# A state-space layer with routed experts on eight cores: bound steps, check, last pair and store rearranged, and a norm output written by ScalarE

## The edit

Six things are rearranged. The two bound_u steps of VectorE move from behind t_direct to ahead of uB_far. check_own moves from behind pair 5 of the experts to the end of the front, and check_decays from behind pair 6 to ahead of it. ScalarE writes h2_hi, ahead of h2, in place of VectorE. The second half of the last pair's down products goes to bank 0, and VectorE may begin on the first half when that is done. The final product and the store are one operation each. The idle PE products (WARM) change in number, and SyncE and GpSimd have no branch hint.

```diff
@@ -68,8 +68,8 @@
 FRONT_POOL = ["ones", "eps", "minus_one", "ident0", "ident", "center0", "center", "A_neg", "uz", "one_cb", "sign0", "sign", "size0", "size", "gates",
               "scaled0", "scaled1", "zuC", "p0", "p1"]
 MID_PE = ["xc", "var", "x2", "logits"]
-MID_ACT = ["sq", "lnv", "rstd", "h", "x2", "explog"]
-MID_DVE = ["xs", "h_hi", "h_lo", "combine"]
+MID_ACT = ["sq", "lnv", "rstd", "h_hi", "h", "x2", "explog"]
+MID_DVE = ["xs", "h_lo", "combine"]
 ROUTER_STEPS = 24
 
 ALL_PE = ["xc", "var", "in0", "conv1", "res", "pre", "rows"]
@@ -111,7 +111,7 @@
         return [buffer[:, int(end - w):int(end)] for w, end in zip(widths, ends)]
 
     x_all, mask_all = dram("x", [P, PADDED]), dram("mask", [P, PADDED])
-    out = nc.dram_tensor("out", [OWN, DM], F32, kind="ExternalOutput").ap().rearrange("(s p) d -> s p d", p=P)
+    out = nc.dram_tensor("out", [OWN, DM], F32, kind="ExternalOutput").ap().rearrange("(s p) d -> p s d", p=P)
 
     with ctx:
 
@@ -245,7 +245,7 @@
         router = sem("router")
         g_ps, u_ps, sg_ready, raw_ready = sem("g_ps"), sem("u_ps"), sem("sg_ready"), sem("raw_ready")
         down_ps, weighed_ready, routed_ready, acc_ready = sem("down_ps"), sem("weighed_ready"), sem("routed_ready"), sem("acc_ready")
-        unrouted_ready, summed, all_summed = sem("unrouted_ready"), sem("summed"), sem("all_summed")
+        unrouted_ready, summed, all_summed, last_half = sem("unrouted_ready"), sem("summed"), sem("all_summed"), sem("last_half")
         out_ready, out_done = sem("out_ready"), sem("out_done")
 
         ACT_LOADS = [(cvec[:, 0:2], "cvec"), (w_mod01, "w_mod01")]
@@ -262,6 +262,10 @@
         def unit(q):
             return 2 * q
 
+        def down_bank(q, i):
+
+            return bank[0] if q == PAIRS - 1 and i == 1 else ps_down[(q - 1) % DOWN]
+
         def flat(ap):
             return ap.rearrange("p m l -> p (m l)")
 
@@ -275,7 +279,7 @@
         def start_run(engine, r):
 
             if r == 1:
-                engine.wait_ge(out_done, SUB * 16)
+                engine.wait_ge(out_done, 16)
             else:
                 engine.wait_ge(run_done, r - 1)
 
@@ -284,7 +288,9 @@
             name = engine.engine.name
             engine.wait_ge(flag_ready, 1)
             failed = engine.value_load(flag[0:1, 0:1])
-            engine.br_cond(failed == 0, on_true=f"end_{name}", on_false=f"general_{name}").branch_hint(ahead)
+            over = engine.br_cond(failed == 0, on_true=f"end_{name}", on_false=f"general_{name}")
+            if ahead is not None:
+                over.branch_hint(ahead)
             with nc.body(f"general_{name}", valid_engines=[engine.engine]):
                 for r in range(1, CHUNKS + 1):
                     run(r)
@@ -299,9 +305,8 @@
                     sp.dma_start(dst[:], sources[name]).then_inc(done, 16)
 
                 def store(t):
-                    for s in range(SUB):
-                        sp.wait_ge(out_ready, t * SUB + s + 1)
-                        sp.dma_start(out[s], out_sb[:, s]).then_inc(out_done, 16)
+                    sp.wait_ge(out_ready, t + 1)
+                    sp.dma_start(out, out_sb[:]).then_inc(out_done, 16)
 
                 def run(r):
                     start_run(sp, r)
@@ -310,7 +315,7 @@
                     sp.dma_start(mask[:], mask_all[:, at:at + TOK]).then_inc(all_in, 16)
                     if r == CHUNKS:
                         store(1)
-                        sp.wait_ge(out_done, 2 * SUB * 16)
+                        sp.wait_ge(out_done, 32)
 
                 at = (CHUNKS - 1) * VALID
                 sp.dma_start(x[:, COLS[FAR]], x_all[:, at:at + OWN]).then_inc(x_in[FAR], 16)
@@ -323,10 +328,9 @@
                 load(w_gate, "w_gate", w_big[0])
                 load(w_up, "w_up", w_big[1])
                 load(w_down, "w_down", w_big[2])
-                ahead = sp.mark_branch_hint_location()
                 store(0)
-                general_path(sp, run, ahead)
-                sp.wait_ge(out_done, SUB * 16)
+                general_path(sp, run, None)
+                sp.wait_ge(out_done, 16)
 
             @block.tensor
             def _(pe):
@@ -525,7 +529,10 @@
                         pe.wait_ge(summed, t * LAST_STEPS + 2 * SUB * (q - DOWN - WEIGHED))
                     for i in range(2):
                         for s in range(SUB):
-                            last = mm(tokens_of(ps_down[(q - 1) % DOWN], i * SUB + s), tokens_of(act_o[:, q], i * SUB + s), w_down[:, unit(q) + i])
+                            last = mm(tokens_of(down_bank(q, i), i * SUB + s), tokens_of(act_o[:, q], i * SUB + s), w_down[:, unit(q) + i])
+                        if q == PAIRS - 1 and i == 0:
+                            last.then_inc(last_half, 1)
+                            pe.wait_ge(sg_ready, (t + 1) * PAIRS)
                     last.then_inc(down_ps, 1)
 
                 def unrouted_sum(t):
@@ -559,7 +566,7 @@
                     for i in range(SUB):
                         last = mm(ps_logits[:, i * EXPERTS:(i + 1) * EXPERTS], h2[:, i * P:(i + 1) * P], w_router[:])
                     last.then_inc(mid_pe.step("logits"), 1)
-                    pe.wait_ge(mid_dve.sem, mid_dve.done("h_hi", t))
+                    pe.wait_ge(mid_act.sem, mid_act.done("h_hi", t))
                     for q in range(3):
                         gate_up(t, q)
                     unrouted_sum(t)
@@ -771,6 +778,7 @@
                     act.wait_ge(md.sem, md.done("lnv", t))
                     A(sq2[:], sq2[:], ACT.Exp, scale=-0.5).then_inc(md.step("rstd"), 1)
                     act.wait_ge(mid_dve.sem, mid_dve.done("xs", t))
+                    A(h2_hi[:], xs[:], ACT.Identity, bias=sb_).then_inc(md.step("h_hi"), 1)
                     A(h2[:], xs[:], ACT.Identity, bias=sb_).then_inc(md.step("h"), 1)
                     act.wait_ge(mid_pe.sem, mid_pe.done("x2", t))
                     if t == 0:
@@ -918,9 +926,8 @@
                 gates()
                 products()
                 low_weights()
-                ahead = pool.mark_branch_hint_location()
                 tail(0)
-                general_path(pool, run, ahead)
+                general_path(pool, run, None)
 
             @block.vector
             def _(dve):
@@ -1094,6 +1101,8 @@
                     softplus_lost(NEAR)
                     softplus_base(NEAR)
                     softplus_delta(NEAR)
+                    bound_u(check, 0)
+                    bound_u(check, 1)
                     pe_wait("B_far")
                     V.tensor_mul(uB[:, :, SCANNED[FAR]], u[:, :, SCANNED[FAR]], both(ps_Bfar[:, 0:LENGTH[FAR]], LENGTH[FAR])).then_inc(
                         front_dve.step("uB_far"), 1)
@@ -1103,8 +1112,6 @@
                         V.tensor_mul(d_zero[:, :, at:at + LENGTH[part]], delta[:, :, SCANNED[part]], uB[:, :, SCANNED[part]]).then_inc(
                             front_dve.step(f"d_{PART[part]}"), 1)
                     V.tensor_mul(t_direct[:], delta[:, :, OWN_COLS], uzS[:]).then_inc(front_dve.step("t_direct"), 1)
-                    bound_u(check, 0)
-                    bound_u(check, 1)
                     own_wait("d_near")
                     for m in range(TILES):
                         act_wait(f"a_near{m}")
@@ -1120,6 +1127,7 @@
                     pool_wait("gates")
                     V.reciprocal(inv_gb, gb_bounded).then_inc(front_dve.step("inv_gb"), 1)
                     check_pairs(check)
+                    check_own(check)
 
                 class Router:
 
@@ -1233,10 +1241,13 @@
 
                 def weigh(t, q):
 
-                    dve.wait_ge(down_ps, t * (PAIRS - 1) + q)
                     if q == WEIGHED + 1:
                         dve.wait_ge(unrouted_ready, t + 1)
                     for i in range(2):
+                        if q == PAIRS - 1 and i == 0:
+                            dve.wait_ge(last_half, t + 1)
+                        else:
+                            dve.wait_ge(down_ps, t * (PAIRS - 1) + q)
                         for s in range(SUB):
                             at = (2 * (q - 1 - WEIGHED) + i) * SUB + s
                             if at == 4 * SUB:
@@ -1245,7 +1256,7 @@
                                 dve.wait_ge(summed, t * LAST_STEPS + at - SUB + 1)
                             cols, e = slice((i * SUB + s) * DM, (i * SUB + s + 1) * DM), 2 * (q - 1) + i
                             part = so_far[:, s * DM:(s + 1) * DM]
-                            V.scalar_tensor_tensor(part, ps_down[(q - 1) % DOWN][:, cols], combs[:, s, e:e + 1], part, ALU.mult, ALU.add).then_inc(
+                            V.scalar_tensor_tensor(part, down_bank(q, i)[:, cols], combs[:, s, e:e + 1], part, ALU.mult, ALU.add).then_inc(
                                 summed, 1)
 
                 def add_routed(t):
@@ -1260,8 +1271,7 @@
                     dve.wait_ge(mid_act.sem, mid_act.done("rstd", t))
```

(15 more changed lines are left out.)

## The program it belongs to

```python
h = layernorm(x) * (1 + ca) + sa              # x: 1 x 2048 x 128; modulation vectors from silu(c) @ wmod
x = x + ga * mamba(h)                         # inner width 256, 16 states, 4 taps, softplus step size
h = layernorm(x) * (1 + cb) + sb
scores = sigmoid(h @ router_w.T)              # 16 experts in 4 groups: best 2 groups, best 4 experts
routed = sum_e combine[:, e] * ((silu(h @ gate_w[e]) * (h @ up_w[e])) @ down_w[e])
shared = (silu(h @ sh_gate_w) * (h @ sh_up_w)) @ sh_down_w
out = x + gb * (routed + shared)
```

## Where the time went without the edit

| | before |
|---|---|
| time, median of 3 runs | 77.9 us (77.57 to 78.22) |
| profiled execution | 77.36 us |
| its span, slowest core | 75.7 us (cores 74.6 to 75.7) |
| mean granted TensorE clock by core | 0.922 to 0.967 |
| PE busy | 64.0 us (85%) |
| VectorE (DVE) busy | 50.7 us (67%) |
| ScalarE (ACT) busy | 37.5 us (50%) |
| GpSimd (POOL) busy | 26.4 us (35%) |

### Its profile

One profiled execution on the slowest core, in us unless ns is written; L12 is line 12 of the kernel. 1 busy time (PEld: TensorE's weight loads), 2 busy tenths in 40 slices (PEclk: granted clock), 3 DMA queues, 4 the chain that ended last, 5 costly groups with the idle time before them and its releaser, 6 DMA issues.

```text
span 75.7 us, 1388 instructions; the slowest of 8 cores (74.6 to 75.7 us)
## 1 busy us (share of the span) xinstructions
PE 64.0 (85%) x370; PEld 51.7 (68%) x370; DVE 50.7 (67%) x132; ACT 37.5 (50%) x77; POOL 26.4 (35%) x40
## 2 busy tenths in 40 slices
PE   2999999999999999159998998999999999973000
PEld 1346968885877587057776767999999899862000
DVE  0001298881589989999920289977997799898800
ACT  0612697649977966995002459332223998300000
POOL 4200000000857910830699999700000049820000
PEclk9999999999999999995599999999999999999955
DMA  0798999999200000000000000000000000000011
GB/s 0 202 209 214 261 360 360 351 282 331 87 9 4 0 0 0 0 0 0 0 4 0 0 0 0 9 0 0 0 0 4 0 9 0 0 0 0 4 47 40
DMA packets 1963, 5.28 MB, mean 70 GB/s; under 512 B 352, under 2 KB 1120, under 8 KB 1568
## 3 DMA queue, kind: packets, MB, share of 16 engines
q1 hardware_dynamic: 1520, 4.89, 20.8%
q10 hardware_dynamic: 432, 0.26, 1.9%
HBM read 5.02 MB, written 0.13 MB: 68 GB/s over the span
## 4 chain that ended last, share of the span: by engine, by line
PE 65%; DVE 17%; issue 9%; ACT 2%; DVEq 1%; ACTq 0%
PE bank L334 65%; DVE unrouted L1248 3%; DVE v_base L1033 2%; DVE t_direct L1105 2%; DVE h_hi L1263 1%; DVE h_lo L1265 1%; DVE work L1103 1%; DVE uB L1098 1%; DVE zC L1093 1%; DVE uC L1089 1%; DVE v_base L1040 1%; DVE xs L1261 1%; ACT sq L770 1%; DVE bound L958 1%; DVE unrouted L1254 1%
## 5 line engine op out<-in xcount | busy, mean ns | idle before, releaser
L334 PE MATMUL bank<-warm 128*128 128x512 bf16 x32 | 10.6, 472 | 1.4 <-DVE warm L1051 1.4
L334 PE MATMUL bank<-w_down,work 128*128 128x128 f32 x72 | 9.7, 278 | 0.5 <-DVE work L1232 0.4
L334 PEld LDWEIGHTS bank<-w_down,work 128*128 128x128 f32 x72 | 8.8, 191 | 0.9 <-issue 0.9
L786 ACT ACTIVATE work<-bank 128x512 f32<-128x512 f32 x9 | 5.5, 611 | 7.2 <-PE bank L334 7.2
L908 POOL TENSOR_TENSOR weighed<-weighed 128x512 f32<-128x512 f32 x3 | 3.9, 1301 | 13.2 <-ACT weighed L762 13.0
L900 POOL TENSOR_TENSOR w_gate_lo<-w_gate,w_gate_hi 128x384 fp32r<-128x384 f32 x6 | 6.4, 1059 | 3.8 <-DVE scale L1121 3.8
L334 PEld LDWEIGHTS bank<-warm 128*128 128x128 bf16 x32 | 3.6, 116 | 5.6 <-issue 3.7
L1232 DVE TENSOR_TENSOR work<-work,bank 128x512 f32<-128x512 f32 x9 | 6.1, 683 | 0.6 <-ACT work L786 0.6
L900 POOL TENSOR_TENSOR w_up_lo<-w_up,w_up_hi 128x384 fp32r<-128x384 f32 x6 | 6.2, 1030 | 0.0
L883 POOL TENSOR_SCALAR A_neg<-A_pos 128x32 f32<-128x32 f32 x1 | 0.3, 292 | 16.4 <-ACT A_pos L725 16.4
L762 ACT ACTIVATE weighed<-bank,combs 128x128 f32<-128x128 f32 x16 | 4.6, 426 | 1.1 <-DVE combs L1226 1.1
(11 more groups left out here) (195 smaller groups left out, 153.6 us busy)
## 6 DMA issues: line engine op xcount, KB each, us to landing
w_gate<-w_gate_in SPq DMA_DIRECT2D x1, 1152.0 KB, 7.7
w_up<-w_up_in SPq DMA_DIRECT2D x1, 1152.0 KB, 11.0
w_down<-w_down_in SPq DMA_DIRECT2D x1, 1152.0 KB, 13.4
lates<-lates_in SPq DMA_DIRECT2D x1, 272.0 KB, 5.8
setup<-setup_in SPq DMA_DIRECT2D x1, 263.0 KB, 3.4
w_mod<-w_mod_in SPq DMA_DIRECT2D x1, 256.0 KB, 5.6
projs<-projs_in SPq DMA_DIRECT2D x1, 144.0 KB, 5.5
x_sb<-x ACTq DMA_DIRECT2D x1, 128.0 KB, 3.1
```

Of the source, the lines that this page charges most:

```text
L334: return nc.tensor.matmul(out, lhsT, rhs, start=start, stop=stop)
L786: A(sg[:, q % SG_RING], ps_g[q % 2][:], ACT.Silu).then_inc(sg_ready, 1)
```

## Expected

PE was taken to set the end ahead of the second norm, VectorE from there to the store. Routing 1.5, tail 1.1 and store 0.1 summed to 2.7 us off 77.9: 75.2 us, range 73.4 to 76.6.

## On the chip

Run time went down by 3.8%.

| | before | after |
|---|---|---|
| time, median of 4 runs | 78.06 us (77.57 to 78.74) | 74.79 us (74.54 to 75.41) |
| ratio | 1 | 0.9624, 95% interval 0.9586 to 0.9662 |
| span of the profiled execution, slowest core | 75.7 us | 73.1 us (cores 72.2 to 73.1) |
| mean granted TensorE clock by core | 0.922 to 0.967 | 0.965 to 0.993 |

The kernel is 3.8% faster, within the range forecast. Two of the experiments (a third of the low weights, and the check put back) have no ratio, since in every one of their executions cores 4 to 7 took over 1% longer in the median, at a lower clock, than cores 0 to 3; their time is therefore not compared, and the table of experiments uses cores 0 to 3 of each trace.

The account below looks back on a forecast made before the run.

Parts of the forecast that it names:

- the front's gain and what becomes of it: Up to the second norm: its last product at 37.5 instead of 40.57 us; of 3.3 us gained, 1.5 kept through routing.
- PE's new wait: In the expert products: PE will wait about 1 us for the second pair's product.
- what the bound's place does: Ahead of the second norm: u steps before uB_far end PE's 2.42 us idling and half clock; norm 3.0 us earlier.
- t_one hardly moves: End of the front: GpSimd's low weights start after t_one, which hardly moves, so they still end near 48.7 us.
- the tail: Around pair 6: check fills 0.56 us of idle time, 0.68 us reduction moves to the front; 1.2 us, less 0.1 to 0.2.
- the store: At the kernel's end: one final multiply and one store instead of two, about 0.1 us.
- The spare bank for half of the last pair: Last pair's down products: brings little, since VectorE is the later one; no figure given.
- The feared 78.8 us: Expert products: new VectorE waits halve PE's clock for some 4 us, and hintless branches add 1 us; slower, chance 0.03.
- The branches without a hint: At the kernel's end: cost 1 us, as part of the strongest way to slower.

## Review

### Why the prediction was right, and where it was not

Three points of time recur below: t_one, VectorE's last product ahead of the second norm; combs, the routing weights that VectorE computes behind it; and the output product just ahead of the store. Figures without a core are means over the 8 cores.

**The main cause, measured.** The gain is a sum: the traced span fell by 2.4 us, from 75.05 to 72.65. The largest proven part, about half of it, is the check's decay steps, put ahead of pair 6 and away from GpSimd's adds: with the check put back, combs to the output product took 12.88 instead of 11.67 us, 1.2 us. One store for two is the next: with two stores again the kernel took 0.9721 of the time before instead of 0.9624, 0.7 to 0.8 us, of which the trace shows 0.7. The third is the shorter stretch from t_one to combs (22.86 to 21.71 us, 1.15 us), less 0.29 us that the front before it lost and 0.22 us by which the front began later. Of the 1.15 us, two parts were tried alone: the bound's steps account for 0.56 us (0.3 us net of what they cost ahead of t_one), and the norm's high half on ScalarE for 0.1 on the cores that kept full clock. The rest, some 0.5 us, was not tried. Most of it can be the clock, which in the front fell to half on seven of eight cores before and on three after. Before, six of the cores on which it fell took 22.9 us and the one on which it did not took 22.05, so four cores fewer are worth about 0.4 us in the mean, an estimate from these two figures. Whether the clock fell less often for PE's shorter wait or for the changed idle products isn't separated.

**Right in mechanism, half right in size: the front's gain and what becomes of it.** I said that the norm would come 3.0 us earlier after t_one and that 1.5 us, about half of what the front and the high half give, would reach the end, since GpSimd's low weights end no earlier and VectorE's small steps are slow among them. The norm output followed t_one by 5.01 us instead of 7.40, and t_one to combs fell by 1.15 us, about half of that. The 3.0 us and the 1.5 us were met where the clock had fallen before and stayed full after, as between the slowest core of each trace (7.40 to 4.37 and 22.92 to 21.37 us); on core 1, which had full clock in both, it was 1.36 and 0.69 us. The reason was tested: with GpSimd computing only a third of the low weights, the place of the bound's steps moved the norm by 2.66 us and combs by the same 2.66 us; with all low weights it moved the norm by 2.2 and combs by 0.56 us. The Trainium skill, page "SBUF — State Buffer", section "Who interferes with whom", states that a VectorE instruction with two SBUF inputs contends with a GpSimd instruction that reads SBUF, and that the later one to issue fully blocks. By that, the trace agrees: a two-input step of 8 columns took 0.85 to 0.98 us beside the low weights and 0.16 us without them, while the check's reduction (one input) took 0.19 us both beside GpSimd's adds and ahead of them.

**Right: PE's new wait.** I said about 1 us for pair 1's product. It was 1.1 us on four cores, 1.7 us on core 6, and none on the three whose norm came late. No run removes it alone, so whether it cost anything stays open.

**Partly missed: what the bound's place does.** I gave the whole 3.0 us to the removal of PE's 2.42 us wait and the half clock behind it. In the kernel before, core 1 had the same 2.4 us wait at full clock, and its norm came 5.73 us after t_one where most had 7.40: whether the clock falls differs between the cores of one execution, and I had read it from one core. After the change it still fell on cores 0, 5 and 7 (on core 5 the granted clock was 0.50 between 34 and 36 us), with a wait of only 0.8 us. With only the bound's steps put back the norm was 2.2 and not 3.0 us later, but PE waited only 1.3 to 1.5 us there, in part because its granted clock was 0.81 from 17 to 22 us, ahead of the wait. So the 0.3 us net belong to that shorter wait; what the move is worth against a wait of 2.4 us was not measured.

**Missed: t_one hardly moves.** It came 0.29 us later after uzS, the product that VectorE computes at about 25 us. Pushed back by the bound's steps, one of d_zero's two products met GpSimd's p_one and took 1.22 instead of 0.69 us, while the bound's second step, now away from GpSimd, took 0.16 instead of 0.43. The front's start besides came 0.22 us later; no step of the change lies in it, and its cause is not known.

**Right sum, wrong mechanism: the tail.** I forecast 1.1 us from filling an idle 0.56 us and moving a 0.68 us reduction to the front; it was 1.07. But I kept the decay steps at their old 3.84 us. They shrank to 1.6 us, because GpSimd does not yet add, and then VectorE waited 1.44 us for the silu of pair 7, and 0.3 and 0.2 us for PE. Two errors of about 2 us each cancelled, which is luck. Nor did the reduction's move free anything: pair 6's product began 2.0 us after combs before and 2.4 us after the change. Behind it the next limit is ScalarE, which does eight weighed copies (2.2 us) ahead of pair 7's silu.

**Missed: the store.** I took 0.1 us for one store and one product instead of two; it is 0.7. The DMA of the second half is issued behind the first, and from the start of the first issue to the end of the second it took 0.8 to 2.4 us, where a single one takes 0.4. The Trainium skill, page "DMA: Bandwidth & Descriptors", section "Anatomy of one DMA — SWDGE (gpsimd) path", gives, for a DMA issued by GpSimd, a fixed cost near 2.0 us whatever its size. These stores are issued by SyncE, but the trace agrees in that half the size did not shorten it: 128 KB landed 2.2 to 2.8 us after the issue, by core, and the two of 64 KB in the kernel before in a median of 2.2 to 3.3 us. The spare bank for half of the last pair, of which I expected little, was not tried alone; VectorE shows no wait for the last pair's down product before or after the change.

**The total.** Forecast 2.7 us off, 75.2 us; measured 3.3 us between the medians and 2.9 us by the ratio (0.0376 of 78.06). That it fits so well is partly luck. By segments the front and the routing gave 0.6 us (1.15 - 0.29 - 0.22) where I had 1.5, the tail 1.1 as forecast, and the store with its product 0.7 where I had 0.1: an excess of 0.9 and a lack of 0.6. They add up to the 2.4 us of the traced spans; where the further 0.5 to 0.9 us of the times lie, one traced execution doesn't show. The feared 78.8 us did not come. The branches without a hint cost at most 0.2 us (3.74 us behind the output product with two stores and no hint, 3.55 with two stores and hints), and behind the wait for pair 1 the clock stayed at full speed on all eight cores. But that danger was near: with only the high half back on VectorE this wait was 2.1 us on two cores, the clock fell to half inside the expert products, and both lost 0.7 us.

### What to carry to other kernels

Before pricing an earlier start of a chain of small VectorE steps, ask what GpSimd runs beside it in absolute time: here a fixed block of GpSimd work swallowed half or more of a gain ahead of it, and the same steps moved from beside a GpSimd operation to an empty place can lose four fifths of their time. When a step is taken out of one engine's tail, look for the next engine that the tail waits for before counting the gain. At the end of a kernel, two stores in a row can cost more than the overlap of the first one saves.

### What the runs showed of the hardware

- VectorE's two-input steps wait for the GpSimd operation in progress rather than share: 8 columns in 0.85 to 0.98 us beside 1.0 us GpSimd operations, 0.16 us alone. A step may also slip between two GpSimd operations: the same 16-column step took 0.16 us on the slowest core and 1.05 us on core 6, and combs came 0.6 us later there. The low weights cost VectorE 3.0 us up to combs (21.69 against 18.71 us), of which 0.4 us come back behind it.
- The granted clock after one and the same 2.4 us of idle PE fell on seven cores and stayed at full speed on core 1; there the norm came 1.7 us earlier. After the change cores 0, 5 and 7 had a norm 1.7 us later than the rest (6.06 against 4.38 us), and their rows show half clock ahead of it. One core's clock is no basis for pricing a wait.
- Two stores of 64 KB from one queue ended the span 3.3 to 4.4 us after the output product, one of 128 KB 2.6 to 3.2 us. The second of the two issues took 0.4 to 1.9 us in the run with two stores, a single one 0.4 us.
